# A fused retention, attention and expert layer: Vector work moved to other slots, and the next batch's key projection placed in slot 8

## What was changed

The norm statistics of a batch (VectorE) and their factors (GpSimd) are computed one iteration earlier, in slots 14 and 15, with the loads of the input moved to suit. The gate's silu goes from slot 5 to slot 7, the second norm's product in slot 6 behind the unit's `gate`, the third group's scaling on GpSimd from slot 17 to slot 19, and the down product of slot 17 to slot 18. The key projection `rk` goes from slot 16 to slot 8 and to bank 6; ScalarE adds its bias on the way out of PSUM, and GpSimd multiplies by the cosine table in slot 10, where VectorE did both in slot 16.

```diff
...
     b, c = i - 1, i - 2
-    front = [("aq", 0), ("ak", 1), ("rk", 0), ("rks", 1), ("rq", 0), ("rqs", 1), ("kT", 0)]
+    front = [("aq", 0), ("ak", 1), ("rks", 0), ("rq", 1), ("rqs", 0), ("kT", 1)]
     uses = []
     if i < 0:
-        uses += [("xnT", 2), ("hT", 3)]
+        uses += [("xnT", 2), ("hT", 3), ("rk", 6)]
     for s in range(K if i >= 0 else 0):
...
             uses += [((f"ga{u}", of), expert_bank("ga", u, of)), ((f"up{u}", of), expert_bank("up", u, of))]
+        if ahead and s == 8:
+            uses += [("rk", 6)]
         if Bs and s == 4:
...
         qk_done = sig("rotary_sums_done", 2)
+        kc_done = sig("key_cosine_done", 1)
         rhi_done, rlo_done = sig("rotary_high_done", 2), sig("rotary_low_done", 2)
...
+            def next_input(b):
+
+                sp.wait_ge(*xn_done.count(b, NT))
+                sp.dma_start(d_xn[bass.ds(b, 1)].rearrange("o p n -> p (o n)"), xn[:].rearrange(flat)).then_inc(xn_spilled.sem, 16)
+                if b < B - 1:
+                    sp.wait_ge(*hn_done.count(b, NT))
+                    sp.dma_start(x_in[:], x_tiles(b + 1)).then_inc(x_ld.sem, 16)
+
             def slot_rotary(b, g):
...
                 tiles = "o p (i d) -> p (o i) d"
-                if A:
-                    xn_to = d_xn[bass.ds(i, 1)].rearrange("o p n -> p (o n)")
-                    x_next = None if last else x_tiles(i + 1)
                 if Bs:
...
                     out_to = out[bass.ds(c, 1)].rearrange("o (i p) d -> p (o i) d", p=P)
-                if A:
-                    sp.wait_ge(*xn_done.count(i, NT))
-                    sp.dma_start(xn_to, xn[:].rearrange(flat)).then_inc(xn_spilled.sem, 16)
-                    if not last:
-                        sp.wait_ge(*hn_done.count(i, NT))
-                        sp.dma_start(x_in[:], x_next).then_inc(x_ld.sem, 16)
                 if A:
...
                     sp.dma_start(s_to, s_out[:].rearrange(flat)).then_inc(s_spilled.sem, 16)
+                if ahead:
+                    next_input(i + 1)
                 if A:
...
+            next_input(0)
             spill_qk(0, first=True)
...
                     has_unit = (Bs if s >= CS else C) and unit >= 0
-                    last_unit, of_last = unit_at(s - 2), (b if s - 2 >= CS else c)
+                    made = {GAPS[1] + 1: GAPS[1], GAPS[1] + 2: GAPS[1] - 1}.get(s, s - 2)
+                    last_unit, of_last = unit_at(made), (b if made >= CS else c)
                     has_down = (Bs if s - 2 >= CS else C) and last_unit >= 0
...
                     if A and s == 0:
-                        pe.wait_ge(*bank_read("rqs", i - 1))
+                        pe.wait_ge(*bank_read("kT", i - 1))
                         max_scores(i, s, 1)
...
                         transposed_scaled(i + 1)
+                    if ahead and s == 8:
+                        project(i + 1, "rk", w_rk, xnT)
                     if ahead and s == 16:
-                        project(i + 1, "rk", w_rk, xnT)
                         project(i + 1, "rks", w_rks, xnT)
...
                 use, tab = (("rq", cos_q), ("rqs", sin_q), ("rk", cos_k), ("rks", sin_k))[n]
-                if n in (0, 2):
+                if n in (0, 3):
                     v.wait_ge(*qk_done.before(b))
...
                         context(i, i, 1)
-                    if Bs and s == 6:
-                        norm2(i)
                     if Bs and s == 7:
...
                         gate(units, unit)
+                    if Bs and s == 6:
+                        norm2(i)
                     if Bs and s == 5:
...
                     if ahead and s == 16:
-                        rotary_term(i + 1, 2)
                         rotary_term(i + 1, 3)
...
                         gates(i, 1)
-                    if A and s == 5:
+                    if A and s == 7:
                         gate_silu(i)
-                    if ahead and s == 4:
-                        norm_stats(i + 1)
+                    if i == 0 and s == 4:
+                        norm_stats(1)
+                    if A and i + 2 < B and s == 14:
+                        norm_stats(i + 2)
                     if Bs and s == 9:
...
             low_parts(0)
-            for n in (2, 3, 0, 1):
+            for n in (3, 0, 1):
                 rotary_term(0, n)
...
                 a.copy(ak_hi[:], bankof("ak")).then_inc(ahi_done.sem, 1)
+
+            def key_biased(b):
+
+                if b:
+                    a.wait_ge(*gs_done.count(b - 1, 1))
+                a.wait_ge(*bank_full("rk", b - 1))
+                a.activation(rot[:, 2, :], bankof("rk"), ACT.Identity, bias=colb[:, 2:3]).then_inc(*read("rk"))
...
                             broadcast(b, e)
+                    if ahead and s == 8:
+                        key_biased(i + 1)
                     if ahead and s == 17:
...
             a.wait_ge(loaded_act.sem, 16 * n_loads[loaded_act])
+            key_biased(0)
             key_high(0)
...
+            def key_cosine(b):
+
+                p.wait_ge(*bank_read("rk", b - 1))
+                p.tensor_tensor(rot[:, 2, :], rot[:, 2, :], cos_k[:], ALU.mult).then_inc(kc_done.sem, 1)
+
             def key_sum(b):
-                p.wait_ge(*bank_read("rk", b - 1))
+                p.wait_ge(*kc_done.count(b, 1))
                 p.wait_ge(*bank_read("rks", b - 1))
...
                     has_weight = (Bs if s > CS else C) and unit >= NF
+                    if ahead and s == 10:
+                        key_cosine(i + 1)
                     if ahead and s == 17:
...
                         query_low(i + 1)
-                    if ahead and s == 4:
-                        norms(i + 1)
+                    if i == 0 and s == 4:
+                        norms(1)
+                    if A and i + 2 < B and s == 15:
+                        norms(i + 2)
                     if A and s in (8, 12, 16):
...
                         combine(b)
-                    if A and s in (11, 13, 17):
-                        scale(i, {11: 0, 13: 1, 17: 2}[s])
+                    if A and s in (11, 13, 19):
+                        scale(i, {11: 0, 13: 1, 19: 2}[s])
                     if Bs and s == 1:
...
             norms(0)
+            p.wait_ge(loaded.sem, 16 * n_loads[loaded])
+            key_cosine(0)
             key_sum(0)
```

## What the kernel has to compute

```python
x = L0_attn_x                                   # 16 batches, 512 rows, 128 columns, float32
xn = _layernorm(x, axis=-1)
s = _L0_attn_ref(xn, ...)                       # retention, 16 heads of 8 (values of 16)
g = _silu(_L0_ffn_ref(xn, ...))                 # softmax attention, 16 heads of 8, then experts
x = x + s * g
...
# in _L0_attn_ref
k = ((x @ Wk + bk) * scaling).reshape(B, S, H, key_dim).transpose(0, 2, 1, 3)
v = x @ Wv + bv
g = x @ Wg + bg
qr = q * cos + _rotate_every_two(q) * sin
kr = k * cos + _rotate_every_two(k) * sin
qk = jnp.einsum('bhsd,bhtd->bhst', qr, kr) * mask
...
out = (out - mu) / jnp.sqrt(var + 1e-05)        # per head
out = jax.nn.silu(g) * out
return out @ Wo + bo
...
# in _L0_ffn_ref
h = rmsnorm(X, norm1_w)
scores = jnp.einsum('bshd,bthd->bhst', q, k) * scale
attn = jax.nn.softmax(scores, axis=-1)
X = X + ctx @ wo
h2 = rmsnorm(X, norm2_w).reshape(B * S, d)
topw, topi = jax.lax.top_k(probs, TOP_K)        # 2 of 8 experts, computed densely
shared = swiglu(h2, sh_gate, sh_up, sh_down)
gate = jnp.einsum('td,edf->etf', h2, e_gate)
up = jnp.einsum('td,edf->etf', h2, e_up)
eout = jnp.einsum('etf,efd->etd', jax.nn.silu(gate) * up, e_down)
spec = jnp.einsum('etd,te->td', eout, combine)
return X + moe_out
```

## The kernel as it stood

| | |
|---|---|
| time, median of 3 | 2133.79 us (2128.28 to 2134.56) |
| the profiled execution | 2130.51 us, span 2128.2 us |
| busy TensorE | 1989.2 us (93%) |
| busy VectorE | 1598.8 us (75%) |
| busy ScalarE | 1008.4 us (47%) |
| busy GpSimd | 876.2 us (41%) |
| chain of waits that ended last | TensorE 72%, GpSimd 9%, VectorE 8%, issue 5%, ScalarE 4% |

### Its profile

The page is one execution under the profiler, slowest core; times in us unless marked ns, Lnnn a source line. Parts: engine busy times, 40 slices in busy tenths (PEclk is TensorE's granted clock), DMA queues, the critical chain, the costliest instruction groups (busy, mean ns, idle before and its releaser), DMA issues.

```text
span 2128.2 us, 36652 instructions
## 1 busy us (share of the span) xinstructions
PE 1989.2 (93%) x13408; PEld 1105.8 (52%) x13408; DVE 1598.8 (75%) x2802; ACT 1008.4 (47%) x1623; POOL 876.2 (41%) x872
## 2 busy tenths in 40 slices
PE   5888999999999999999999999999999999999987
PEld 2435455554555555455555545555465555545544
DVE  6657688786968878697786868878687886868745
ACT  2344545444454545445454544545444454544532
POOL 3232433534354443434434353353425434343434
PEclk7688999999999999999999999999999999999999
DMA  7031322414123141312314132231412314132101
GB/s 226 26 106 38 99 83 64 121 34 137 41 86 106 44 141 38 119 60 79 105 43 149 37 102 77 67 117 37 142 32 79 105 43 149 37 110 65 51 24 60
DMA packets 127043, 174.52 MB, mean 82 GB/s; under 512 B 21521, under 2 KB 50961, under 8 KB 126865
## 3 DMA queue, kind: packets, MB, share of 16 engines
q1 hardware_dynamic: 106848, 137.23, 21.2%
q10 hardware_dynamic: 20016, 34.95, 5.4%
HBM read 107.87 MB, written 64.23 MB: 81 GB/s over the span
## 4 chain that ended last, share of the span: by engine, by line
PE 72%; POOL 9%; DVE 8%; issue 5%; ACT 4%; DMA 1%; DVEq 1%; SPq 0%; ACTq 0%; POOLq 0%
PE psum L551 67%; PE psum L557 3%; ACT arena L1309 2%; DVE hid L1106 2%; POOL hid L1595 2%; PE psum L713 2%; DVE mx L1008 2%; POOL gn L1547 1%; DVE xn_b L1055 1%; ACT hid L1382 1%; DVE rsc L969 1%; POOL lnc L1494 1%; POOL lnc L1502 1%; POOL rs L1563 1%; POOL rs L1561 1%
## 5 line engine op out<-in xcount | busy, mean ns | idle before, releaser
L1309 ACT ACTIVATE arena<-psum 128x1024 f32<-128x1024 f32 x512 | 525.0, 1025 | 437.3 <-PE psum L551 432.9
L1008 DVE TENSOR_REDUCE mx<-psum 128x2 f32<-128x1024 f32 x512 | 624.8, 1221 | 111.0 <-PE psum L551 107.1
L1595 POOL TENSOR_TENSOR hid<-hid,wbc 128x512 f32<-128x512 f32 x256 | 335.4, 1313 | 349.5 <-DVE hid L1112 326.7
L1106 DVE SCALAR_TENSOR_TENSOR hid<-hid,psum 128x512 f32<-128x512 f32 x288 | 197.1, 684 | 200.7 <-ACT hid L1382 200.6
L1547 POOL TENSOR_TENSOR gn<-gn,neghalf 128x16 f32<-128x16 f32 x64 | 186.2, 2909 | 363.7 <-DVE gn L993 363.7
L551 PE MATMUL psum<-hid,w_down 128*128 128x512 f32 x576 | 298.6, 600 | 2.8 <-POOL hid L1595 2.4
L551 PE MATMUL psum<-arena,vt 128*26 128x512 f32 x2048 | 284.4, 628 | 17.2 <-ACT arena L1309 17.0
L551 PE MATMUL psum<-aqp,akp 26*128 26x512 f32 x1024 | 260.9, 505 | 22.6 <-ACT arena L1309 22.0
L551 PE MATMUL psum<-akp,aqp 24*128 24x512 f32 x1024 | 267.8, 513 | 8.6 <-DMA akp<-d_ak 8.6
L551 PEld LDWEIGHTS psum<-aqp,akp 26*128 26x128 f32 x1024 | 96.2, 185 | 284.0 <-issue 163.3
L1112 DVE TENSOR_TENSOR hid<-hid,psum 128x512 f32<-128x512 f32 x288 | 195.8, 680 | 31.1 <-PE psum L551 30.7
(11 more groups left out here) (181 smaller groups left out, 3049.3 us busy)
## 6 DMA issues: line engine op xcount, KB each, us to landing
wbc<-d_w ACTq DMA_DIRECT2D x128, 256.0 KB, 3.3
aqp<-d_aq SPq DMA_DIRECT2D x256, 48.0 KB
akp<-d_ak SPq DMA_DIRECT2D x256, 48.0 KB
d_rk<-rot SPq DMA_DIRECT2D x48, 256.0 KB, 3.2
d_rq<-rot SPq DMA_DIRECT2D x48, 256.0 KB, 3.5
rqp<-d_rq SPq DMA_DIRECT2D x256, 48.0 KB
rkp<-d_rk SPq DMA_DIRECT2D x256, 48.0 KB
d_aq<-aq_hi SPq DMA_DIRECT2D x32, 256.0 KB, 3.0
```

The costliest lines, as they stand in the source:

```text
L1008: v.tensor_reduce(mx[:, i, h:h + 2], pair(use, b), AX_X, ALU.max).then_inc(*read(use, b))
L1106: v.scalar_tensor_tensor(t, t, 1.0, bankof(f"ga{u}", b), ALU.add, ALU.mult).then_inc(*read(f"ga{u}", b))
L1309: a.activation(PT[:, k:k + 2, :], pair(use), ACT.Exp).then_inc(*read(use))
L1595: p.tensor_tensor(t, t, wbc[:, e % WB, :], ALU.mult).then_inc(hidw.sem, 1)
```

## On the chip

Faster: a run takes 2.9% less time than it did.

The changed kernel took 2068.51 us (median of four runs, 2066.85 to 2084.62) beside 2134.18 us of the kernel before (2128.28 to 2140.73): a ratio of 0.9709, 95% interval 0.9653 to 0.9764. The profiled execution took 2067.6 us, span 2065.8 us, which is 62.4 us less than the span before.

What follows compares the result with a forecast made beforehand. TensorE was taken to bound the kernel; waits won of 1.5, 1.0 and 0.2 us plus 1.0 us of clock sum to 3.7 us a batch, about 50 us over 15 batches after give-back: 2084 us, 8 in 10 between 2052 and 2119.

Steps and rivals of the forecast that it cites:

- TensorE bounds the kernel, and only its waits can be won: Whole batch of 127.1 us: TensorE busy 122.76 us, about 4.3 us idle; the change adds and removes almost no TensorE work.
- Waits of slots 18 and 19: Slots 18 and 19: GpSimd's third-group scaling precedes the query sum; scaling last and a down product in slot 18 win 1.0 us.
- The low clock: Right after slots 18 and 19: granted clock 0.76 over 7 us, worth up to 1.7 us; 1.0 us counted.
- Slots 5 and 6: VectorE busy 6.95 of 7.00 us while TensorE waits; moving work out wins 1.5 us of about 2.2.
- The wait for the masked scores: Slots 5 and 6: TensorE waits 1.2 us a batch for masked retention scores, part of the 2.2 us of which 1.5 is won.
- Slot 8: Key projection fills part of a 0.8 us wait for the exponentials, but the silu delays VectorE's start: 0.2 us net.
- VectorE's shorter slot 16 worth nothing: Slot 16: VectorE's shorter work there was claimed to win no time.
- About 0.4 us a batch given back to later waits: Over 15 batches, 0.4 us of each batch's 3.7 us gain was expected to return as later waits.

## Review

### Why the prediction was right, and where its terms were off

Forecast were 2084 us with a range of 2052 to 2119, measured 2068.51: the direction and the range held, the gain was 66 us instead of 50. Main cause of the measured outcome: TensorE no longer waits at the end of each batch, in slots 18 and 19. Before, it waited there because GpSimd computed the third group's scaling ahead of the query sum and because slot 18 had too little work between a unit's gate and up products. With only these two moves put back the kernel took 2104.29 us, 36 us of the gain gone; with the scaling alone put back 2085.35 us, with the down product alone 2079.94 us. The other parts, the moves around slots 5 to 7 and the key projection, follow with about 0.75 us a batch each. A period below is the time from one batch's retention output to the next's.

- **TensorE bounds the kernel, and only its waits can be won: right.** Its matmuls are unchanged, a batch at full clock fell from 125.43 to 121.96 us, and TensorE's busy time in a full-clock batch stayed at 120.1 us (120.05 in a batch of before, 120.08 after).
- **Waits of slots 18 and 19, taken as 1.0 us a batch: the cause was right, the size was half.** With both moves put back the shortest period grew by 1.95 us. The forecast was read from a batch in which TensorE ran slowly behind the two waits of slot 18, 0.3 us each, at a granted clock of 0.75 between the up products of slots 18 and 19, and so reached slot 19 late. In batches at full clock two more follow in slot 19, 0.8 us for the exponentials and 0.3 us for the gate product.
- **The low clock, taken as 1.0 us a batch: the size was near, the place in part wrong.** Before, the mean period lay 126.42 - 125.43 = 0.99 us above the shortest; after, 0.05 us. That it comes with the late waits is shown by their return: with both moves put back six of twelve periods had it again, with either put back alone one of twelve, in the changed kernel none. But about 0.39 of the 0.99 us came from two falls of the clock in slot 6, behind the wait for the gate product there (1.5 and 3.1 us, spread over twelve periods). No kernel with a part put back showed such a fall in slot 6, so what set these two off stays open.
- **Slots 5 and 6, taken as 1.5 us from four moves (norm statistics out, their factors out, silu to slot 7, gate ahead of the second norm): the step that failed.** The statistics and factors carry nothing: with them alone put back the mean period was 121.99 us against 122.01. They lay in slot 4, from 1049.64 to 1055.1, ahead of the stretch from 1056 to 1063 whose full VectorE they were to relieve. With the silu and the order of the second norm put back as well it was 122.75 us, so all four moves are worth 0.74 us a batch. The forecast took VectorE's 6.95 busy us of 7.00 for work; about 1.0 us of it was the second norm held up by GpSimd, 1.88 us for instructions that take 0.87 after the change. The wait for the masked scores, counted as won in part, stayed at 1.2 us a batch.
- **Slot 8, taken as 0.2 us net: too small.** With the key projection put back alone, periods were 0.75 us longer: the projection costs TensorE 0.86 us in slot 16, and in slot 8 only 0.16 us, as it fills a wait for the exponentials. The delay that the forecast netted against it is 0.34 us (the steps over slots 7 to 9 with the moves of slots 5 to 7 and with them put back). That the silu alone makes it was not tested.
- **VectorE's shorter slot 16 worth nothing: right.** With its work put back TensorE did not wait for VectorE there.
- **About 0.4 us a batch given back to later waits: near.** Of the 1.17 us won between slots 5 and 6, 0.10 and 0.34 us came back as longer steps in slots 6 to 9, the second being the delay just named. Behind slot 19 nothing was given back: all steps outside of the slots named agree within 0.04 us.

The parts add up: put back one by one, the late moves, those around slots 5 to 7 and the projection lengthen the mean period by 2.56, 0.74 and 0.75 us, 4.05 of 4.41 us. The remaining 0.36 us are about what the two falls of the clock in slot 6 cost.

### What to carry to other kernels

On an engine that is idle more than half of the time, the order of its list can still cause another engine's waits (GpSimd was busy for 41% of the span here, and moving one group's scaling was worth 1.25 us a batch): put what another engine waits for ahead of what nobody needs yet, and give the bound engine work that is ready where it would sit between two dependent products. Read the waits of several batches before sizing them, since one that runs at a low clock hides waits that the others have. And before moving work off a busy engine, see whether its long instructions are long in every slot: time in which an instruction is held up by another engine counts as busy.

### What the runs showed of the hardware

VectorE and GpSimd hold each other up, and the records show the waiting as a longer instruction. In the kernel before, around slot 6 (the silu, the second norm's factor, a weighting product, the second norm):

```profile
1056.32 1.27 DVE L980 SCALAR_TENSOR_TENSOR gin<-rot,gin 128x1024 f32<-128x1024 f32 x1
1056.59 1.05 POOL L1561 TENSOR_TENSOR rs<-rs,consts 128x4 f32<-128x4 f32 x1
...
1058.70 1.27 POOL L1595 TENSOR_TENSOR hid<-hid,wbc 128x512 f32<-128x512 f32 x1
1058.76 1.88 DVE L1055 TENSOR_SCALAR xn_b<-X,rs 128x128 f32<-128x128 f32 x4
```

With the moves around slots 5 to 7 put back it is the same: the second norm's four products took 1.88 us when they began at 553.44 beside a GpSimd product that ran until 553.37 + 1.27 = 554.64, and with the norms alone put back 0.87 us, as they began when that product ended. In the other direction a GpSimd step of 0.20 us took 1.05 us under the silu and ended with it. VectorE's copies of 128x16 in the kernel before took between 0.17 and 1.27 us; one of 1.27 us, at 1042.64, began 0.04 us behind a GpSimd product of 1.28 us. The Trainium skill, "SBUF — State Buffer", "Who interferes with whom", says that a VectorE instruction with two SBUF inputs contends with a GpSimd instruction that reads SBUF, and that in the two-port modes, which `tensor_scalar` and copies can enter, whoever starts first keeps the shared ports for the whole instruction. The trace agrees in both directions, with the lengths above; in which mode the second norm ran it does not show.

The granted clock fell although TensorE never waited long. With the scaling and the down product put back TensorE was busy for 12.32 of 14 us, its waits 0.3 to 0.8 us each, and the next 7 us ran at 0.76 of full clock on average, so part of them at 1.2 and part at 2.4 GHz. It fell in every second batch, in two of the six already behind the two waits of slot 18, which every batch has; what decides between them is not shown.
